# Four-layer transformer block on one core: attention staged two units ahead, an unrolled output loop, and WKV totals and seams moved from VectorE to GpSimd and ScalarE

## The chip, the cores and the metric

One program on one core of a Trainium2 chip. The metric is the device time of one execution in microseconds; lower is better. The engines are named as the profile names them: PE (TensorE), DVE (VectorE), ACT (ScalarE), POOL (GpSimd) and SP (the queue that issues the transfers).

## What is computed

Four residual sub-layers, all in float32, on x of 4 sequences x 512 tokens x 256 channels (2048 tokens):

```python
x = x + _L0_attn_ref(_layernorm(x), wq, wk, wv, wo)      # 32 query heads, 8 key heads of 8, rotary, causal softmax
x = x + _L0_ffn_ref(_layernorm(x), ...)                  # 8 experts, top 2 of sigmoid scores, 2 shared experts
x = x + _L1_attn_ref(_layernorm(x), ...)                 # RWKV-6: token mixing, data-dependent decay, WKV, group norm
x = x + _L1_ffn_ref(_layernorm(x), ...)                  # 16 experts, top 2 of softmax, shared expert
```

The part of the third that matters here is the recurrence over time, with one decay per token and channel:

```python
decay = jnp.exp(-jnp.exp(w))
def step(S, inp):
    r_t, k_t, v_t, d_t = inp
    kv = k_t[..., :, None] * v_t[..., None, :]
    y = jnp.einsum('bhj,bhji->bhi', r_t, S + u[None, :, :, None] * kv)
    return (d_t[..., None] * S + kv, y)
```

## The kernel before

P is 128, B is 4 (sequences), ST is 4 (token tiles of 128 in a sequence), DC is 2 (halves of the 256 channels). X, the residual, stays on chip from start to end. The program is a row of stages with a barrier between two of them, and inside a stage each engine runs its own list of instructions in order, tied to the others by semaphores. The stages: attention projections, attention groups, attention output, the first mixture of experts (shared part, routed part, first sums), RWKV, the second mixture.

**Projections** (`attention_projections`, L164). Eight units U of two token tiles each. For a unit, DVE normalises the tiles (`normalise`, L254), PE transposes them (`turn_rows`, L356), ACT copies the transposed tiles out (`xT_out`, L318), PE multiplies them with the weights (`project`, L364), DVE applies the rotary tables (`rotate`, L264 and L268), POOL adds the two rotated terms (L229), and ACT and DVE split the sum into three bf16 parts (`part_out` L330, `first_rest` L275, `last_part` L281). `values_out` (L323) copies the value columns out of the same bank. `statistics(b)` (L238 to L243) makes mean and variance of a sequence when its X has landed, ACT takes the root. DVE's order in a turn of its loop is: normalise(U+1), statistics in every second turn, rotate(U), first_rest(U-1), last_part(U-2). PE's is: turn_rows(U+1), project(U). The SP list loads X of sequence 0, the identity, the weights, cos, sin, then X of sequences 1 to 3.

**Output** (`attention_output`, L651). Eight half sequences of two tiles. `lay` (L674) copies the heads together on DVE, PE transposes (L709), ACT copies out (L697), PE multiplies with wo (L718), DVE adds to X and makes statistics (`add`, L680 and L685). `pairs` (L151) writes the order for DVE, ACT and PE: first(0), first(1), second(0), then a hardware loop over the sequences with first, second, first, second. On DVE the result is lay(k+1), add(k), lay(k+2), add(k+1): lay(k+2) stands behind add(k) and is issued only when add(k) is through. On PE it is turn(k+1), project(k), turn(k+2), project(k+1).

**First sums** (`FirstSums`, L1109). After the routed experts the two expert rows of each token are read back (`load`, L1125, four transfers for sequence 0) and added to X with their weights (`combine`, L1136), then statistics (L1140, L1143). `combine` waits for all four transfers. Sequences 1 to 3 are read and combined inside the RWKV stage; their buffers are those of the second `tot`, z, V and G.

**RWKV** (`rwkv`, L1482 on). `front(b)` makes the mixes and projections of a sequence, `back(b)` the recurrence, norm, gate and output; `WEAVE` interleaves front(b+1) with back(b) on every engine. POOL begins the stage by clearing five tiles (L1591 to L1594): both R, A, hi and a column of xs; DVE and PE wait for all five before anything else. The recurrence of a tile of 128 tokens goes by seven levels n with half lengths h = 1, 2, 4 ... 64. At each level and for each half q of the channels:

- PE multiplies K with the later halves of R into a bank (L2026, eight matmul records), once R and K of the level before are scaled (`rl_made`, `rr_made`, `kl_made`);
- POOL multiplies the bottom rows of R by the decay totals (L1636), DVE the top rows (L1741) and K (L1743), each after the bank is filled;
- DVE multiplies neighbouring totals into the totals of the next level (L1748), from 256 elements at level 0 to 4 at level 6, waiting for POOL's and PE's readers;
- DVE copies the level's seams from the bank into A under a mask (L1755, `copy_predicated`, 512 elements).

Then PE transposes K (`kT`), ACT copies it out (L1845), and PE multiplies A, V, R and the state (L2048, L2050, L2058).

Of the kernel before, what the change touches and what calls it, by code (L numbers as in the profile page):

```python
# [150 lines left out]
def pairs(engine, first, second):  # L151

    first(0, 0)
    first(0, 1)
    second(0, 0)
    with engine.Fori(1, B) as b:
        first(b, 0)
        second(b - 1, 1)
        first(b, 1)
        second(b, 0)  # L160
    second(B - 1, 1)
# [489 lines left out]
def attention_output(nc, X, W, consts, heads, halves):  # L651
# [4 lines left out]
    with ExitStack() as stack:  # L656
# [11 lines left out]
        def _(dve):  # L668
# [18 lines left out]
            pairs(dve, lay, add)  # L687
# [3 lines left out]
        def _(act):  # L691
# [7 lines left out]
            pairs(act, turned_out, lambda b, half: None)  # L699

        @block.tensor
        def _(pe):
# [19 lines left out]
            pairs(pe, turn, project)  # L722
# [386 lines left out]
class FirstSums:  # L1109

    def __init__(self, shop, X, y, weight, ln):
# [9 lines left out]
    def load(self, sp, b, tiles):  # L1121

        for t, tile in enumerate(tiles):
            self.pair[ST * b + t] = tile
            sp.dma_start(tile, pair_of(self.y, ST * b + t)).then_inc(self.paired[b], 16)  # L1125

    def combine(self, dve, b):
# [367 lines left out]
def rwkv(nc, X, W, consts, ln):  # L1495
# [24 lines left out]
    with ExitStack() as stack:  # L1520
# [790 lines left out]
```

## Time and profile before

| | us |
|---|---|
| median of 3 runs | 1607.91 (1604.89 to 1613.38) |
| the profiled execution | 1608.61 |
| its span, first to last instruction | 1606.9 |
| granted TensorE clock, mean over the span | 0.924 of full |

| engine | busy us | share of the span | instructions |
|---|---|---|---|
| PE | 1357.5 | 84% | 6951 |
| DVE | 735.5 | 46% | 1712 |
| POOL | 485.9 | 30% | 635 |
| ACT | 483.4 | 30% | 1027 |

Stages by the start of their first instructions: projections 0 to 75, attention groups to 403, output to 437, first mixture to 978 (its last 12 us are the first sums), RWKV to 1349, second mixture to 1607. The table of engines is an average over all of them. To learn what a change in one stage can give, read that stage alone, and in it the engine that is never idle, or the wait that ends last.

### The profile page before, as it was taken

Reading aid. Unit: us, or ns where it says so; the run is one execution under the profiler, and the core shown is the slowest. Engines: PE = TensorE matmul, PEld = TensorE weight load, DVE = VectorE, ACT = ScalarE, POOL = GpSimd, SP = SyncE. Lnnn points to the kernel's source line nnn. Section 1 sums busy time; section 2 is a strip of 40 time slices with the busy share of each in tenths; the row PEclk is TensorE's granted clock in tenths of the full one; section 3 lists DMA queues with packets and bytes.
Section 4 is the critical chain, followed back from the end, with each engine's and each line's share of the span. In section 5 each row is a group of like instructions: output and inputs, shape, how many; then the busy total and the mean of one; then the engine's idle time right before and its main releaser. Section 6 shows DMA issues by size and latency. Waiting matters only on the chain. (4 is left out here: it accounts for less than half of the span.)

```text
span 1606.9 us, 22240 instructions
## 1 busy us (share of the span) xinstructions
PE 1357.5 (84%) x6951; PEld 850.1 (53%) x6952; DVE 735.5 (46%) x1712; ACT 483.4 (30%) x1027; POOL 485.9 (30%) x635
## 2 busy tenths in 40 slices
PE   5489999999589999899999991978887874889992
PEld 2245555554446545566666660555555563446661
DVE  5657777774542111022222224585858574522224
ACT  2337776776220111112221220303130302013332
POOL 2213333333006000022222211343333321445673
PEclk8759999999989999999999995999999977999996
DMA  3022222220092000101111106200000003302335
GB/s 105 7 74 55 53 56 66 53 55 4 15 399 89 1 0 13 55 30 36 37 35 39 33 27 200 109 0 1 1 0 1 1 1 101 74 17 78 95 96 180
DMA packets 48268, 92.10 MB, mean 57 GB/s; under 512 B 12700, under 2 KB 25180, under 8 KB 46044
## 3 DMA queue, kind: packets, MB, share of 16 engines
q1 hardware_dynamic: 37884, 68.50, 13.6%
q0 software_dynamic: 10304, 22.59, 4.7%
q8 instruction: 43, 0.70, 0.2%
q14 instruction: 37, 0.30, 0.1%
HBM read 69.09 MB, written 21.97 MB: 57 GB/s over the span
## 5 line engine op out<-in xcount | busy, mean ns | idle before, releaser
L523 DVE TENSOR_REDUCE attn_neg<-attn_bank_s 128x1 f32<-128x384 f32 (+3 forms) x352 | 206.0, 637 | 89.8 <-PE attn_bank_s L596 81.5
L551 ACT ACTIVATE attn_PT<-attn_bank_e 128x512 f32<-128x512 f32 (+1 forms) x352 | 181.2, 565 | 94.4 <-PE attn_bank_e L610 82.1
L1358 PE MATMUL m0r_gu<-m0w_up,m0r_xgT 128*128 x468 | 176.4, 527 | 0.0
L594 PE MATMUL attn_bank_s<-attn_KT,attn_QT 72*128 72x384 bf16 (+3 forms) x512 | 144.4, 317 | 5.6 <-DMA attn_KT<-attn_q 5.6
L1079 PE MATMUL m0s_gu<-m0s_XT,m_w_shared_gu 128*128 (+1 forms) x320 | 140.3, 599 | 3.9 <-DMA m_w_shared_d<-m_shared_d 3.9
L752 POOL DMA_INDIRECT m_xg<-m_xn,m_token x86 | 82.7, 962 | 183.4 <-DVE m_token L1009 102.0
L610 PE MATMUL attn_bank_e<-attn_QT,attn_KT 75*128 75x256 bf16 (+3 forms) x512 | 129.5, 307 | 2.2 <-DMA attn_QT<-attn_m 1.6
L1358 PEld LDWEIGHTS m0r_gu<-m0w_up,m0r_xgT 128*128 128x128 f32 x468 | 86.9, 192 | 78.1 <-issue 76.1
L491 POOL TENSOR_SCALAR_AFFINE_SELECT attn_PT<-attn_PT 128x512 f32<-128x512 f32 x128 | 81.2, 634 | 153.4 <-ACT attn_PT L551 153.4
L1314 DVE TENSOR_TENSOR m0r_h<-m0r_silu,m0r_gu 128x640 f32<-128x640 f32 x39 | 32.0, 822 | 179.5 <-ACT m0r_silu L1279 179.5
L596 PE MATMUL attn_bank_s<-maskq,identb 128*128 128x128 bf16 x512 | 104.4, 229 | 0.0
L1079 PEld LDWEIGHTS m0s_gu<-m0s_XT,m_w_shared_gu 128*128 128x128 f32 x320 | 61.4, 193 | 79.8 <-issue 75.4
L1241 POOL DMA_INDIRECT m_y<-m0r_y,m_row x39 | 38.3, 983 | 207.4 <-ACT m0r_y L1287 207.4
L2026 PE MATMUL rwkv_bank<-rwkv_R,rwkv_K 128*128 128x128 f32 x448 | 71.2, 315 | 28.2 <-DVE rwkv_K L1743 28.2
L626 PE MATMUL attn_bank_o<-attn_PT,attn_values 128*32 128x512 f32 (+3 forms) x1024 | 91.3, 451 | 0.9 <-ACT attn_PT L551 0.7
L2026 PEld LDWEIGHTS rwkv_bank<-rwkv_R,rwkv_K 128*128 128x128 f32 x448 | 63.8, 221 | 37.0 <-issue 36.9
L1636 POOL TENSOR_TENSOR rwkv_R<-rwkv_R,rwkv_tot 64x256 f32<-64x256 f32 x56 | 48.2, 865 | 111.4 <-PE rwkv_bank L2026 110.6
L1038 ACT ACTIVATE m0s_silu<-m0s_gu 128x512 f32<-128x512 f32 x40 | 23.9, 597 | 175.6 <-PE m0s_gu L1079 175.6
L594 PEld LDWEIGHTS attn_bank_s<-attn_KT,attn_QT 72*128 72x128 bf16 x512 | 51.9, 101 | 44.0 <-DVE attn_neg L523 33.4
L1088 PE MATMUL m0s_ybank<-m_w_shared_d,m0s_work 128*128 128x256 f32 x320 | 70.1, 380 | 6.0 <-DVE m0s_work L979 6.0
L979 DVE TENSOR_TENSOR m0s_work<-m0s_silu,m0s_gu 128x512 f32<-128x512 f32 x40 | 27.5, 688 | 103.3 <-ACT m0s_silu L1038 103.3
L1279 ACT ACTIVATE m0r_silu<-m0r_gu 128x640 f32<-128x640 f32 x39 | 27.4, 703 | 155.0 <-PE m0r_gu L1358 155.0
(305 smaller groups left out, 2357.7 us busy)
## 6 DMA issues: line engine op xcount, KB each, us to landing
m0w_up<-m_up SPq DMA_DIRECT2D x8, 1280.0 KB, 16.9
attn_QT<-attn_q SPq DMA_DIRECT2D x48, 192.0 KB
m1w_up<-m_up SPq DMA_DIRECT2D x4, 1408.0 KB, 15.6
m1r_pair<-m_y SPq DMA_DIRECT2D x16, 256.0 KB, 3.7
attn_q<-attn_SQ SPq DMA_DIRECT2D x16, 240.0 KB, 2.4
m_w_down_early<-m_down SPq DMA_DIRECT2D x4, 768.0 KB, 26.5
m_w_down_early<-m_down SPq DMA_DIRECT2D x4, 704.0 KB
m_w_shared_gu<-m_shared_gu SPq DMA_DIRECT2D x2, 1280.0 KB, 7.6
```

Of the source, the lines that this page charges most:

```text
L491: pool.affine_select(diagonal, diagonal, [[0, REP], [1, P]], ALU.is_ge, zero, base=0, channel_multiplier=-1).then_inc(s["p_masked"], 1)
L523: dve.tensor_reduce(neg[:, g % 2].rearrange("p (a i) -> p a i", i=ST)[:, a0:a1, i], by_head(bank_s[at % BANKS_S], a1 - a0, (i + 1) * P), A ...
L551: act.activation(PT[:, (ST * g + j) % PTS, a0 * width:a1 * width], bank_e[at % BANKS_E][:, 0:(a1 - a0) * width], ACT.Exp, scale=SCALE).the ...
L594: pe.matmul(bank[:, at0:at0 + width], QT[0:STACK, m % RING, a, half, i * P:(i + 1) * P], KT[0:STACK, m % RING, half, 0:width], start=True, ...
L596: mm = pe.matmul(bank[:, at0 + width - P:at0 + width], identb[:], maskq[:], start=False, stop=True)
L610: mm = pe.matmul(bank[:, at0:at0 + width], KT[:, m % RING, half, j * P:(j + 1) * P], QT[:, m % RING, a, half, j * P:S], start=True, stop=True)
L626: mm = pe.matmul(bank_o[32 * a:32 * a + 32, n * P:S], values[:, g, n, :], PT[:, (ST * g + n) % PTS, a * width:(a + 1) * width], start=n == ...
L752: pool.indirect_dma_start(out=route["xg"][:, j % AHEAD, :], out_offset=None, in_=d["xn"], in_offset=bass.IndirectOffsetOnAxis(route["token ...
L1079: mm = pe.matmul(gu[0:n, 2 * (c % 2) + half, :], wgu[:, dc, col:col + n], rhs, start=dc == 0, stop=dc == DC - 1)
L1088: mm = pe.matmul(ybank[t % 2][:, 0:D], hT[0:n, c, t * P:(t + 1) * P], wd[0:n, c, :], start=c == 0, stop=c == NS - 1)
L1358: mm = pe.matmul(gu[:, i, 0:n], xgT[:, u % 2, c * P:(c + 1) * P], W["up"][:, bass.ds(e, 1), c, col:col + n].rearrange("p a n -> p (a n)"), ...
L2026: mm = pe.matmul(bank[:, t * P:(t + 1) * P], K[:, q, t * P:(t + 1) * P], right, start=True, stop=True)
```

## The change

1. Projections: DVE normalises two units ahead (normalise(U+2) in the turn of rotate(U)); ACT copies the values before the first part; statistics and roots move with it; SP loads sin behind X of sequence 1.
2. Output: `pairs` and its hardware loop are gone; all eight halves are written out. DVE now has lay(k+2) in front of add(k). PE's order is the same as before.
3. First sums of sequence 0: one semaphore for each of the four transfers, and tile by tile: both products and the statistics of a tile before the next tile.
4. RWKV, clearing: POOL clears only hi and the column of xs. ACT clears R and A by a copy of the identity with scale 0 (two activations for each R, one for A), the first R after xs, the rest after hi. The waits for `zeros` move to the first reader; DVE, PE and ACT wait for the five `cleared` before the levels of sequence 0.
5. RWKV, totals: the product of neighbouring totals (L1748) goes from DVE to POOL, right behind POOL's product on R of the same level and half.
6. RWKV, seams: for levels 4, 5 and 6 (`BY_ACT = 4`) DVE no longer copies under a mask; ACT copies the 4, 2 or 1 rectangles of the level (16, 32 or 64 rows by 128, 256 or 512 elements). PE waits for the seams of levels 3 to 6 before it uses A.

```diff
-            sp.dma_start(sin[:], W["c_sin"]).then_inc(s["tables_loaded"], 16)
             for b in range(1, B):
+                if b == 2:
+                    sp.dma_start(sin[:], W["c_sin"]).then_inc(s["tables_loaded"], 16)
                 sp.dma_start(X[:, ST * b:ST * (b + 1), :], W["x_view"][b]).then_inc(ln["loaded"][b], 16)
...
             statistics(0)
             normalise(0)
+            normalise(1)
+            statistics(1)
             for U in range(UNITS2 + 2):
-                if U + 1 < UNITS2:
-                    if (U + 1) % 2 == 0:
-                        normalise(U + 1)
-                    else:
-                        normalise(U + 1)
-                        if U // 2 + 1 < B:
-                            statistics(U // 2 + 1)
+                if U + 2 < UNITS2:
+                    normalise(U + 2)
+                    if U % 2 == 1 and (U + 3) // 2 < B:
+                        statistics((U + 3) // 2)
                 if U < UNITS2:
                     rotate(U)
...
             xT_out(0)
+            root_of(1)
             for U in range(UNITS2 + 1):
                 if U + 1 < UNITS2:
                     xT_out(U + 1)
-                    if (U + 1) % 2 == 1 and U // 2 + 1 < B:
-                        root_of(U // 2 + 1)
+                if U + 2 < UNITS2 and U % 2 == 1 and (U + 3) // 2 < B:
+                    root_of((U + 3) // 2)
                 if U < UNITS2:
+                    values_out(U)
                     part_out(U, 0)
-                    values_out(U)
...
-            pairs(dve, lay, add)
+            lay(0, 0)
+            lay(0, 1)
+            for b in range(B):
+                for half in range(2):
+                    if 2 * b + half + 2 < 2 * B:
+                        lay(b + 1, half)
+                    add(b, half)
...
-            pairs(pe, turn, project)
+            turn(0, 0)
+            for b in range(B):
+                for half in range(2):
+                    following = 2 * b + half + 1
+                    if following < 2 * B:
+                        turn(following // 2, following % 2)
+                    project(b, half)
...
+        for t, T in enumerate(tiles if b == 0 else ()):
+            dve.wait_ge(self.paired_first[t], 16)
+            for k in range(2):
+                if k:
+                    dve.wait_ge(self.summed, 2 * t + 1)
+                dve.scalar_tensor_tensor(X[:, T, :], self.pair[T][:, k * D:(k + 1) * D], self.weight[:, T, k:k + 1],
+                                         X[:, T, :], ALU.mult, ALU.add).then_inc(self.summed, 1)
+            dve.wait_ge(self.summed, 2 * t + 2)
+            dve.bn_stats(self.halves[:, T, :], X[:, T, :]).then_inc(self.halved, 1)
...
-            for i in range(2):
-                pool.memset(Rs[i][:], 0.0).then_inc(s["zeros"], 1)
-            pool.memset(A[:], 0.0).then_inc(s["zeros"], 1)
...
                         pool.tensor_tensor(v, v, block_totals(tot, bottom, 64, q, n, 0, h),
                                            ALU.mult).then_inc(s["rr_made"], 1)
+                        if n:
+                            pool.wait_ge(s["rl_made"], UP + m - DC + 1)
+                            pool.wait_ge(s["kl_made"], UP + m - DC + 1)
+                        settle("tot_made", m + 1)
+                        cur = tot[:, q, n % 2, 0:S // h].rearrange("p (n two) -> p n two", two=2)
+                        pool.tensor_tensor(tot[:, q, (n + 1) % 2, 0:S // (2 * h)], cur[:, :, 0], cur[:, :, 1],
+                                           ALU.mult).then_inc(s["tot_made"], 1)
...
-                        if n:
-                            dve.wait_ge(s["rr_made"], UP + m - DC + 1)
+                        if 0 < n < BY_ACT:
                             read(dve, b, ("a", n - 1, q))
-                        cur = tot[:, q, n % 2, 0:S // h].rearrange("p (n two) -> p n two", two=2)
-                        dve.tensor_tensor(tot[:, q, (n + 1) % 2, 0:S // (2 * h)], cur[:, :, 0], cur[:, :, 1],
-                                          ALU.mult).then_inc(s["tot_made"], 1)
-
+
+                        if n >= BY_ACT:
+                            continue
...
+            def clear_other_head(R):
+
+                for a, rows in ((1, top), (0, bottom)):
+                    act.activation(R[rows, :, :, a, :].rearrange("p q t n -> p (q t) n"),
+                                   ident[rows, :].unsqueeze(1).to_broadcast([64, DC * ST, P]),
+                                   ACT.Copy, scale=0.0).then_inc(s["cleared"], 1)
...
+                for n, h in enumerate(LEVELS):
+                    for q in range(DC if n >= BY_ACT else 0):
+                        key = ("a", n, q)
+                        read(act, b, ("a", BY_ACT - 1, q))
+                        filled(act, b, key)
+                        data = bk[key][:].rearrange("p (x n) -> p x n", n=64)
+                        into = A[:, q].rearrange("p t a n -> p (t a) n")
+                        for i in range(64 // h):
+                            rows = slice(2 * h * i, 2 * h * i + h)
+                            act.activation(into[rows, :, 2 * h * i + h:2 * h * (i + 1)], data[rows, :, h * i:h * (i + 1)],
+                                           ACT.Copy).then_inc(s["placed"] if i < 64 // h - 1 else bk.reads(key), 1)
                     yield
```

## Rows read from the trace of the kernel before

**Rows 1.** Stretches: length, busy us and (instructions) per engine, granted clock, DMA share, GB/s.
```profile
11.88:75.00 63.12, 33.22 (x84) 17.46 (x82) 43.03 (x124) 20.18 (x63) 14.87 (x17) 0.79 0.04 13
...
403.20:436.70 33.50, 20.48 (x96) 15.99 (x96) 15.45 (x48) 5.71 (x16) 0.00 (x0) 0.95 0.00 0
1124.30:1151.90 27.60, 19.58 (x110) 14.78 (x111) 27.54 (x57) 1.67 (x3) 10.32 (x13) 0.93 0.00 1
```
**Rows 2.** Waits in 10 to 74: engine, line, releaser, us, times, longest.
```profile
DVE proj_turned L264 <- PE proj_bank_p L364: 18.7, 12, 3.1
```
**Rows 3.** Timeline, projections: start, length, engine, line, operation, count, idle before.
```profile
11.88 1.41 DVE L238 BATCH_NORM_STATS2 proj_stats<-X 128x6 f32<-128x256 f32 x4 [3.19 <-DMA X<-L_attn_x]
...
42.22 1.11 PE L356 MATMUL proj_bank_x<-ident,proj_xn 128*128 128x128 f32 x4 [3.64 <-DVE proj_xn L254]
...
72.13 1.69 DVE L281 TENSOR_TENSOR attn_heads<-proj_rest,attn_heads 128x320 bf16<-128x320 f32 x4
```
**Rows 4.** Timeline, output.
```profile
413.82 0.71 PE L709 MATMUL attn_out_bank_t<-ident,attn_out_ao 128*128 128x128 f32 x4 [1.50 <-DVE attn_out_ao L674]
...
417.91 0.65 PE L709 MATMUL attn_out_bank_t<-ident,attn_out_ao 128*128 128x128 f32 x4 [1.65 <-DVE attn_out_ao L674]
...
430.38 3.62 PE L718 MATMUL attn_out_bank_y<-wo,attn_out_aoT 128*128 128x256 f32 x16
...
434.38 0.74 DVE L685 BATCH_NORM_STATS2 halves<-X 128x6 f32<-128x256 f32 x2
```
**Rows 5.** One tile's instructions (first sums): ns min/median/max, first to last start, landing.
```profile
L1136 DVE SCALAR_TENSOR_TENSOR X<-m0r_pair,m_weight,X x8: 476/476/484, 971.0 to 973.7; 128x256 f32<-128x256 f32 x8
L1125 SPq DMA_DIRECT2D m0r_pair<-m_y x4: 326/432/434, 965.5 to 966.8; - x4
...
DMA to landing us min/median/max: 2.6/3.4/4.1
```
**Rows 6.** Timeline, start of RWKV.
```profile
990.96 3.25 DVE L1136 SCALAR_TENSOR_TENSOR X<-rwkv_tot,m_weight,X 128x256 f32<-128x256 f32 x8 [4.21 <-DMA rwkv_tot<-m_y]
...
1005.24 0.59 ACT L1845 ACTIVATE rwkv_hi<-rwkv_bank 32x512 f32<-32x512 f32 x1 [2.33 <-PE rwkv_bank L1922]
...
1011.35 0.59 ACT L1845 ACTIVATE rwkv_tw<-rwkv_bank 64x512 f32<-64x512 f32 x1 [5.53 <-PE rwkv_bank L1922]
```
**Rows 7.** Groups in 1120 to 1153, one sequence's levels: count, busy us, mean ns, idle.
```profile
L1755 DVE COPY_PREDICATED rwkv_A<-rww_mask,rwkv_bank 128x512 f32<-128x512 int32 x14 | 12.2, 868 | 0.0
L1636 POOL TENSOR_TENSOR rwkv_R<-rwkv_R,rwkv_tot 64x256 f32<-64x256 f32 x14 | 11.9, 855 | 30.0 <-PE rwkv_bank L2026 30.0
...
L1748 DVE TENSOR_TENSOR rwkv_tot<-rwkv_tot 128x256 f32<-128x256 f32 (+6 forms) x14 | 5.4, 385 | 0.0
```
**Rows 8.** Timeline, levels 3 to 5 of the last sequence.
```profile
1297.96 0.63 POOL L1636 TENSOR_TENSOR rwkv_R<-rwkv_R,rwkv_tot 64x256 f32<-64x256 f32 x1 [0.85 <-PE rwkv_bank L2026]
1298.01 0.86 DVE L1743 TENSOR_TENSOR rwkv_K<-rwkv_K,rwkv_tot 128x256 f32<-128x256 f32 x1
1298.80 0.17 DVE L1748 TENSOR_TENSOR rwkv_tot<-rwkv_tot 128x32 f32<-128x32 f32 x1
1298.90 0.69 DVE L1755 COPY_PREDICATED rwkv_A<-rww_mask,rwkv_bank 128x512 f32<-128x512 int32 x1
...
1299.01 1.13 PE L2026 MATMUL rwkv_bank<-rwkv_R,rwkv_K 128*128 128x128 f32 x8 [1.13 <-DVE rwkv_K L1743]
1299.50 0.41 DVE L1741 TENSOR_TENSOR rwkv_R<-rwkv_R,rwkv_tot 64x256 f32<-64x256 f32 x1
...
1302.79 0.40 DVE L1741 TENSOR_TENSOR rwkv_R<-rwkv_R,rwkv_tot 64x256 f32<-64x256 f32 x1
```
**Rows 9.** POOL's largest product of two tiles: ns min/median/max.
```profile
L1616 POOL TENSOR_TENSOR rwkv_xf<-rwkv_tmp,rwkv_xs x40: 1084/1092/2140, 1007.2 to 1270.5; 128x512 f32<-128x512 f32 x40
```
**Rows 10.** ACT's copies out of a bank by form, ns min/median/max.
```profile
L1845 ACT ACTIVATE rwkv_V<-rwkv_bank x16: 383/383/385, 1028.4 to 1269.2; 128x256 f32<-128x256 f32 x16
...
L1845 ACT ACTIVATE rwkv_K<-rwkv_bank x8: 597/597/597, 1017.1 to 1253.8; 128x512 f32<-128x512 f32 x8
```

More of the change, by code:

```diff
@@ L148, in attention @@
         attention_output(nc, X, W, consts, heads, ln["halves"])
[L151 to L161, printed above, removed]
 def attention_projections(nc, X, W, consts, ln, heads, values):
@@ L697, in turned_out @@
                     act.activation(aoT[:, t, :], bank_t[t][:, 0:D], ACT.Copy).then_inc(s["aoT_made"], 1)
-            pairs(act, turned_out, lambda b, half: None)
+            for b in range(B):
+                for half in range(2):
+                    turned_out(b, half)
         @block.tensor
@@ L720, in project @@
                     mm.then_inc(s["y_psum"], 1)
-            pairs(pe, turn, project)
+            turn(0, 0)
+            for b in range(B):
+                for half in range(2):
+                    following = 2 * b + half + 1
+                    if following < 2 * B:
+                        turn(following // 2, following % 2)
+                    project(b, half)
 AHEAD = 4
@@ L1116, in __init__ @@
         self.paired = [shop.sem(f"paired_of{b}") for b in range(B)]
+        self.paired_first = [shop.sem(f"paired_first{t}") for t in range(ST)]
         self.summed, self.halved, self.aggr_made, self.veps_made, self.root_made, self.rstd_made = (
@@ L1124, in load @@
             self.pair[ST * b + t] = tile
-            sp.dma_start(tile, pair_of(self.y, ST * b + t)).then_inc(self.paired[b], 16)
+            sp.dma_start(tile, pair_of(self.y, ST * b + t)).then_inc(self.paired[b] if b else self.paired_first[t], 16)
     def combine(self, dve, b):
@@ L1130, in combine @@
         tiles = range(ST * b, ST * (b + 1))
-        dve.wait_ge(self.paired[b], 16 * ST)
-        for k in range(2):
+        if b:
+            dve.wait_ge(self.paired[b], 16 * ST)
+        for t, T in enumerate(tiles if b == 0 else ()):
[7 more added lines that the diff above has]
+            dve.bn_stats(self.halves[:, T, :], X[:, T, :]).then_inc(self.halved, 1)
+        for k in range(2 if b else 0):
             for t, T in enumerate(tiles):
@@ L1137, in combine @@
                                          X[:, T, :], ALU.mult, ALU.add).then_inc(self.summed, 1)
-        for t, T in enumerate(tiles):
+        for t, T in enumerate(tiles if b else ()):
             dve.wait_ge(self.summed, 2 * n + ST + t + 1)
@@ L1440 @@
 LEVELS = [1 << i for i in range(7)]
+BY_ACT = 4
 PAIR = 2
@@ L1659, in _ @@
         def _(dve):
-            dve.wait_ge(s["zeros"], UP + 5)
             def front(b):
@@ L1679, in front @@
                     read(dve, b, ("xT", t))
+                if b == 0:
+                    dve.wait_ge(s["zeros"], UP + 2)
                 dve.tensor_tensor(dx[:], xs[:, :, 0:S], xs[:, :, 1:S + 1], ALU.subtract).then_inc(s["dx_made"], 1)
@@ L1857, in front @@
                                    ACT.Copy).then_inc(bk.reads(key), 1)
+                if b == 0:
+                    clear_other_head(Rs[0])
                 yield
                 yield
+                if b == 0:
+                    act.wait_ge(s["zeros"], UP + 2)
                 move(("lo",), lo[:], S, ACT.Tanh)
                 move(("hi",), hi[0:D_MIX], S, ACT.Tanh, rows=slice(0, D_MIX))
+                if b == 0:
+                    clear_other_head(Rs[1])
+                    columns = [P, DC * ST * PAIR, P]
+                    act.activation(A[:].rearrange("p q t a n -> p (q t a) n"), ident[:].unsqueeze(1).to_broadcast(columns),
+                                   ACT.Copy, scale=0.0).then_inc(s["cleared"], 1)
                 yield
@@ L1893, in back @@
                 move = mover(b)
-                for _ in range(NL):
+                if b:
+                    read(act, b - 1, ("out", ST - 1))
+                else:
+                    act.wait_ge(s["cleared"], UP + 5)
+                for n, h in enumerate(LEVELS):
[9 more added lines that the diff above has]
+                                           ACT.Copy).then_inc(s["placed"] if i < 64 // h - 1 else bk.reads(key), 1)
                     yield
@@ L2015, in back @@
                 pe.wait_ge(s["r_made"], UP + 2 * DC * (b + 1))
+                if b == 0:
+                    pe.wait_ge(s["cleared"], UP + 5)
                 for n, h in enumerate(LEVELS):
@@ L2033, in back @@
                 yield
-                for q in range(DC):
-                    read(pe, b, ("a", NL - 1, q))
+                for n in range(BY_ACT - 1, NL):
+                    for q in range(DC):
+                        read(pe, b, ("a", n, q))
                 pe.wait_ge(s["rl_made"], UP + DC * NL * (b + 1))
```

4 lines of the change are left out of this document (2 added, 2 removed).

## The prediction, made before the changed kernel was run

> **What bounds the kernel now.** The stages are parted by barriers, so a gain in one is a gain of the whole, and each is read alone. I read the table of stretches first (which engine is never idle), then the waits of the stages that the change touches, then their timelines for what stands in front of the late instruction.
>
> Projections: from 11.88 us to the barrier at 75 DVE is busy 43.03 of 63.12 us and PE 33.22, at a granted clock of 0.79 [rows 1]. No engine is full; it is a loop of waits. DVE's one large wait is 18.7 us for PE's projection [rows 2], and PE in turn stood 3.64 us before a transpose, waiting for DVE's normalised rows [rows 3]. Those rows are issued by DVE one unit ahead only, behind the parts of older units, and project(U) stands behind turn_rows(U+1) on PE.
>
> Output: DVE 15.45 and PE 20.48 of 33.50 us [rows 1]. From one transpose group to the next is 417.91 - 413.82 = 4.1 us, and PE waits 1.65 us before it for `lay` [rows 4], which stands behind `add`.
>
> RWKV levels: from the first to the last seam of a sequence DVE is busy 27.54 of 27.60 us, PE 19.58, POOL 10.32, ACT 1.67 [rows 1]. Here DVE is the bound, and the sequence after it cannot start its recurrence earlier.
>
> **Projections.** Nothing is removed; the order changes. With rows normalised two units ahead, turn_rows(U+1) finds its input, and project(U) is done while DVE works on unit U-1. What is late next is DVE itself. Its work from 11.88 on is 43.03 us [rows 1] and does not change. The statistics of sequence 1 begin when its X has landed, at 11.88 [rows 3]; sin now lands behind it, so X is perhaps 1 us earlier, but rotate(0) now also waits for statistics, root and two more normalised tiles: I take the two as even. DVE without a stall would end at 11.88 + 43.03 = 54.9, where it now ends at 72.13 + 1.69 = 73.8 [rows 3], 18.9 us earlier. Against that stands the drain: the last unit goes rotate, POOL, ACT, DVE, ACT, DVE with nothing else to do, some 2 us. PE's 33.22 us lie below DVE's 43; only at half clock throughout would they be 33.22 x 0.79 / 0.5 = 52 us and bind (rival b). values_out ahead of part_out frees the bank earlier and costs nothing. I take -17, with -8 (PE at half clock most of the time) and -20 as ends. SP's list only swaps two loads; X of sequences 2 and 3 come behind sin as before.
>
> **Output.** lay(k+2) is issued before add(k), so turn(k+2) never waits for it. PE becomes the bound: a half costs 3.62 / 2 = 1.81 us of projection and about 0.5 of transposes (0.65 with the fill) [rows 4], 2.3 us against 4.1. Seven such steps give 7 x 1.8 = 12.6 if PE were never held; but the last two projections already run back to back [rows 4], and the first one starts as late as now, so five to six steps gain: -8.5, with -6 and -9.5 as ends. DVE's 15.45 / 8 = 1.9 us a half fits below 2.3. The hardware loop goes too; its cost is in the 4.1.
>
> **First sums.** The four reads are issued from 965.5 to 966.8 and land 2.6 to 4.1 us later [rows 5]: the first at about 968.1, the last at 970.9, when DVE begins now. Per tile two products of 0.48 and statistics (1.41 / 4 = 0.35 [rows 3]) with the waits between them make 1.4 us, so three tiles (4.2 us) fill the 2.8 us of the landings. DVE ends 4 x 1.4 = 5.6 us after 968.1, at 973.7, against 975.4 now (970.9 + 8 x 0.41 + 4 x 0.33). -1.5, ends 0 and -2.2.
>
> **RWKV, clearing.** POOL's five clears ahead of everything look like 7 us on the path. They are not: DVE, released, does the first rows and then stands 4.21 us until 990.96 for the transfer of the next sequence's pairs, which SP issues in its own time [rows 6]. So 0. The clears on ACT are covered too: by the slope between its copies of 256 and 512 elements, 0.83 ns an element with 0.17 us fixed [rows 10], the second R (2 x 1.02) and A (1.87) take 3.9 us behind 1005.24 + 0.59, to 1009.7, and the next ACT instruction is due at 1011.35 [rows 6]. If that cover were gone, tw, and with it the decay, would be late by up to 3.9 us, once.
>
> **RWKV, seams.** DVE loses six masked copies a sequence, 0.60 us each from start to next start (1298.90 to 1299.50) [rows 8]: 3.6 us. ACT gets fourteen copies, at 128, 256, 512 elements 0.28, 0.38, 0.60 us (the first by the slope) [rows 10]: 4 x 0.28, 2 x 0.38, 0.60, for two halves 5.0 us, over three levels of 2.6 to 3.3 us, on an engine with 1.67 us of work there. It does not hold the banks: a bank is needed again two levels later. PE needs A only after kT, and there is a projection between.
>
> **RWKV, totals.** DVE loses 14 products a sequence, 5.4 us in the trace [rows 7], part of which is hindrance: K takes 0.86 us where POOL's product runs beside it [rows 8], while R, of as many elements, takes 0.41 alone; 0.45 us for a POOL product of 0.63. The cost of the product on POOL isn't shown. From 0.63 for 256 elements [rows 8] and 1.08 for 512 [rows 9]: 0.18 fixed and 1.8 ns an element, so 0.63, 0.41, 0.29, 0.24, then about 0.2 for the levels, 2.2 us a half, 4.3 a sequence. The part above the fixed 0.18 hinders DVE: 0.45, 0.23, 0.11, 0.06 and little, 1.8 us a sequence. Unhindered totals on DVE cost 0.34 (scaled from R's spacing) down to 0.1 (0.17 long at level 3 [rows 8]), about 2.6 us. So moving them nets 0.8.
>
> The Trainium skill bears on this: SBUF — State Buffer, its section "SBUF: two separate sides", says that GpSimd and VectorE share a port pair as an exclusive lock, and that a VectorE instruction with two SBUF inputs is blocked for the whole of a GpSimd instruction that reads SBUF. K's 0.86 us agrees in kind. By that rule the 4.3 us of POOL products would cost DVE up to 4.3, against 2.6 saved; the case is a rival below.
>
> What then bounds levels 4 to 6? DVE has R, K and one hindrance, 2 x (0.33 + 0.33 + 0.45) = 2.2 us. The loop of one half: PE starts 0.14 after K (1298.87 to 1299.01), 1.13 for the matmuls, 0.1 to release, R 0.33, K 0.41, hindrance 0.45: 2.56 us, against 3.29 now (1299.50 to 1302.79) [rows 8]. POOL: 2 x (0.63 + 0.2), below it. Gain 3 x 0.65 = 1.9 of the 3.6. Levels 0 to 3 stay bound by DVE and give 0.5. Sum 2.4 a sequence, four times: -9.5. Ends: +2 (the port, or ACT late at the end of the sequence) and -20 (all of 5.4 and 3.6 less what the loop holds back, 5 a sequence).
>
> **Rivals.**
> (a) *The totals give nothing and the port eats part of the seams.* Each POOL product blocks DVE for its whole length: 4.3 - 2.6 = 1.7 us a sequence lost, 1.9 won. Levels 0, the rest -27: 1608.6 - 27 = 1582. For: K's 0.86. Against: POOL's products are often held up themselves (0.855 mean against 0.63 [rows 7, 8]), so the harm is shared.
> (b) *The projections stay a loop of waits.* PE, at 0.79 of its clock now [rows 1], stays low and paces rotate: 52 us of PE and the drain from 11.88 on end near 66 where the barrier's last work is now at 73.8; gain 8 instead of 17: 1581. For: PE's clock. Against: with shorter gaps nothing in the rows says that it would fall.
> (c) *Larger:* the levels run at PE's pace of 2 x 1.13 + gaps as soon as DVE is freed: -20, total 1608.6 - 47 = 1561. For: DVE's share of 27.54 in 27.60. Against: the loop of 2.56.
> (d) *Slower: POOL becomes the bound of the levels.* Each level needs R's product (0.855) and a total T of both halves on POOL in order, and DVE's next R waits for the total. A level lasts 27.6 / 7 = 3.94 us now; it must grow by 27 / 28 = 0.96 to 4.9 to eat what the other stages bring, so T must pass 1.6 us in the mean. POOL's product of 512 elements takes 1.08 and 2.14 at the worst [rows 9]; at 2.14 a level would be 6.0, the kernel 1608.6 - 27 + 28 x 2.05 = 1639. Against: the largest total has 256 elements, the mean 73.
> (e) *The order changes do nothing*, since something that no row shows (a transfer, a bank) paces them: only the levels remain, 1599. Against: rows 2 and 4 name the wait.
>
> **How the numbers follow.** -17 - 8.5 - 1.5 - 9.5 = -36.5. Against the profiled execution, 1608.6, that is 1572; the median of the runs is 1607.9, 0.7 lower, so 1572 stands for both. Chances: forecast 0.50, (a) 0.17, (b) 0.15, (c) 0.10, (d) 0.02, (e) 0.06. The range 1556 to 1588 takes in (a), (b), (c) and the ends of the terms that can fall together; it leaves (d), (e) and the doubled ends out. Faster by over 0.5% (about what a measurement of this kernel can tell from no change), that is below 1600, holds for all but (d) and the upper part of (e): faster 0.95, same 0.03, slower 0.02.
>
> **What would show it.** Projections: the barrier at 56 to 60 instead of 75, DVE's wait for PE below 5 us, busy as before. Output: transposes 2.3 us apart, 25 us in place of 33.5. First sums: DVE's first product at 968, not 971. RWKV start: its first product on the next sequence still waits for the transfer. Levels: DVE's stretch 25 us for 27.6, with idle time in levels 4 to 6 before R, waiting for PE; POOL's totals 0.63 falling to 0.2. It is wrong if ACT's small copies take over 0.4 us each, if the totals take over 1 us, or if PE's clock in the projections falls.

## The result, and the profile after

The changed kernel takes 1555.78 us in the median of 4 runs (1551.64 to 1558.85), the kernel before beside it 1609.04 (4 runs, 1604.89 to 1613.38): ratio 0.9667, 95% interval 0.9632 to 0.9703, 53 us faster. A second set on a chip with the experiments (r1 below) gave 1555.58 and 0.9689 (0.965 to 0.9728). The profiled execution took 1557.0 us, span 1555.3, at a clock of 0.933. The prediction was 1572, range 1556 to 1588: the sign and the direction of every changed stage are right, the gain is 53 instead of 36.5, and the median stands 0.2 us below the range.

Where the time went, stage by stage (from the first instruction of a stage to the first of the next, in the two profiled executions):

| stage | before | after | difference | forecast |
|---|---|---|---|---|
| start and projections | 75.0 | 54.1 | -20.9 | -17 |
| attention groups (code unchanged) | 328.9 | 326.3 | -2.6 | 0 |
| output | 32.8 | 22.9 | -9.9 | -8.5 |
| first mixture up to its sums | 528.8 | 529.8 | +1.0 | 0 |
| first sums | 12.8 | 11.1 | -1.7 | -1.5 |
| RWKV | 371.6 | 353.2 | -18.4 | -9.5 |
| second mixture | 257.0 | 258.0 | +1.0 | 0 |

The stretches of the changed kernel that answer to [rows 1]; the columns are the same, and the third is again the levels of sequence 1:

```profile
11.90:54.06 42.16, 27.09 (x85) 15.16 (x83) 40.36 (x115) 20.26 (x64) 15.23 (x16) 0.88 0.06 19
380.35:403.20 22.85, 19.66 (x96) 16.98 (x96) 14.96 (x48) 5.49 (x16) 0.00 (x0) 0.90 0.00 0
1084.13:1109.20 25.07, 19.89 (x111) 13.82 (x112) 22.11 (x37) 6.52 (x18) 14.00 (x26) 0.93 0.00 1
```

In the projections DVE is now busy 40.4 of 42.2 us, so it is the bound, as the sum assumed. In the output PE is, with 19.7 of 22.9. In the levels DVE has fallen from full to 22.1 of 25.1 us, and no engine is full over that stretch.

**Projections.** From the timeline of DVE and, last, the groups of instructions with their idle time (the row that answers to [rows 2]):

```profile
9.65 1.41 DVE L226 BATCH_NORM_STATS2 proj_stats<-X 128x6 f32<-128x256 f32 x4 [0.97 <-DMA X<-L_attn_x]
...
12.67 0.48 DVE L252 TENSOR_TENSOR proj_turned<-proj_bank_p,cos 128x320 f32<-128x320 f32 x1
...
51.19 1.68 DVE L269 TENSOR_TENSOR attn_heads<-proj_rest,attn_heads 128x320 bf16<-128x320 f32 x4
...
L252 DVE TENSOR_TENSOR proj_turned<-proj_bank_p,cos 128x320 f32<-128x320 f32 x16 | 7.7, 480 | 0.4 <-PE proj_bank_p L352 0.4
```

DVE's wait for PE has fallen from 18.7 us to 0.4. The statistics of sequence 1 begin at 9.65 us, not 11.88 [rows 3]; sin no longer lands ahead of that X, which is the likely reason. The last work ends at 51.19 + 1.68 = 52.87.

**Output.** PE's timeline, against [rows 4]:

```profile
385.46 0.60 PE L705 MATMUL attn_out_bank_t<-ident,attn_out_ao 128*128 128x128 f32 x4
385.90 1.89 PE L714 MATMUL attn_out_bank_y<-wo,attn_out_aoT 128*128 128x256 f32 x8
387.63 0.60 PE L705 MATMUL attn_out_bank_t<-ident,attn_out_ao 128*128 128x128 f32 x4
...
396.73 3.62 PE L714 MATMUL attn_out_bank_y<-wo,attn_out_aoT 128*128 128x256 f32 x16
```

A transpose group comes every 387.63 - 385.46 = 2.17 us, with no wait in front of it. Before, the same five steps (from the second transpose group at 409.92 us to the last at 429.83) took 3.98 us each in the mean.

**First sums.** The read is issued at 933.03; DVE, against [rows 5], no longer waits for the fourth landing:

```profile
933.03 1.75 SPq L1128 DMA_DIRECT2D m0r_pair<-m_y  x4
935.69 1.00 DVE L1141 SCALAR_TENSOR_TENSOR X<-m0r_pair,m_weight,X 128x256 f32<-128x256 f32 x2 [8.46 <-DMA m0r_pair<-m_y]
...
941.17 0.36 DVE L1156 BATCH_NORM_AGGREGATE mean_var<-m0r_in_halves 128x2 f32<-128x6 f32 x4
```

The first product starts 2.66 us after the issue, where it was 5.5 (971.0 - 965.5 [rows 5]), and a tile takes 1.37 us.

**RWKV, clearing.** DVE still stands for the next sequence's pairs, 11.9 us after the stage began at 944.1 (12.7 before [rows 6]):

```profile
956.01 3.25 DVE L1149 SCALAR_TENSOR_TENSOR X<-rwkv_tot,m_weight,X 128x256 f32<-128x256 f32 x8 [9.32 <-DMA rwkv_tot<-m_y]
```

**RWKV, levels.** Groups of one sequence's levels (1084.13 to 1109.2; answers to [rows 7]): name, count, busy us, mean ns, idle before with what ended it:

```profile
L1762 DVE TENSOR_TENSOR rwkv_K<-rwkv_K,rwkv_tot 128x256 f32<-128x256 f32 x14 | 9.8, 697 | 0.0
L1772 DVE COPY_PREDICATED rwkv_A<-rww_mask,rwkv_bank 128x512 f32<-128x512 int32 x8 | 7.9, 988 | 0.0
L1760 DVE TENSOR_TENSOR rwkv_R<-rwkv_R,rwkv_tot 64x256 f32<-64x256 f32 x14 | 7.2, 513 | 2.3 <-PE rwkv_bank L2073 2.3
...
L1647 POOL TENSOR_TENSOR rwkv_R<-rwkv_R,rwkv_tot 64x256 f32<-64x256 f32 x13 | 10.5, 808 | 8.5 <-PE rwkv_bank L2073 7.4 <-POOL rwkv_tot L1654 1.0
...
L1654 POOL TENSOR_TENSOR rwkv_tot<-rwkv_tot 128x256 f32<-128x256 f32 x1 | 0.7, 675 | 0.1
...
L1654 POOL TENSOR_TENSOR rwkv_tot<-rwkv_tot 128x8 f32<-128x8 f32 x2 | 0.4, 202 | 0.3 <-POOL rwkv_R L1647 0.3
...
L1940 ACT ACTIVATE rwkv_A<-rwkv_bank 16x128 f32<-16x128 f32 (+2 forms) x14 | 4.8, 345 | 12.8 <-PE rwkv_bank L2073 12.6
```

And levels 5 and 6 of the last sequence in time, against [rows 8]:

```profile
1251.08 0.42 DVE L1760 TENSOR_TENSOR rwkv_R<-rwkv_R,rwkv_tot 64x256 f32<-64x256 f32 x1 [0.21 <-PE rwkv_bank L2073]
...
1251.14 0.84 POOL L1647 TENSOR_TENSOR rwkv_R<-rwkv_R,rwkv_tot 64x256 f32<-64x256 f32 x1 [0.17 <-PE rwkv_bank L2073]
1251.42 0.84 DVE L1762 TENSOR_TENSOR rwkv_K<-rwkv_K,rwkv_tot 128x256 f32<-128x256 f32 x1
1252.15 0.20 POOL L1654 TENSOR_TENSOR rwkv_tot<-rwkv_tot 128x8 f32<-128x8 f32 x1 [0.17 <-POOL rwkv_R L1647]
...
1252.41 2.29 PE L2073 MATMUL rwkv_bank<-rwkv_R,rwkv_K 128*128 128x128 f32 x16 [0.26 <-DVE rwkv_K L1762]
...
1253.57 0.42 DVE L1760 TENSOR_TENSOR rwkv_R<-rwkv_R,rwkv_tot 64x256 f32<-64x256 f32 x1 [0.15 <-PE rwkv_bank L2073]
```

Level 5 lasts 1253.57 - 1251.08 = 2.49 us (3.15 before; level 4 went from 3.29 [rows 8] to 2.31), and PE's matmuls fill 2.29 of it: DVE now waits for PE, 0.15 to 0.21 us in front of R. From the first R to the last of a sequence it is 21.6, 23.2, 23.2 and 20.6 us, before 26.3, 26.1, 26.0 and 25.6: 15.4 us in all, where the sum had 9.5. The other 3 us of the stage's 18.4 lie outside the levels and are not located.

The two sequences of 23.2 us differ from the first, of 21.6, in one level. Level 0 of sequence 0 and of sequence 1, in the same columns as above:

```profile
1007.81:1012.90 5.09, 4.96 (x18) 2.25 (x19) 4.82 (x8) 2.36 (x3) 1.45 (x2) 1.00 0.00 0
1084.13:1090.87 6.74, 6.61 (x18) 2.58 (x19) 4.80 (x7) 1.19 (x2) 1.46 (x2) 0.75 0.00 0
```

The work is the same, and PE is busy for nearly all of either; the granted clock is 1.00 in one and 0.75 in the other, and that is 1.65 us. Before, sequences 0 to 2 all had 5.1 us there; in the changed kernel's profile two of them have 6.74, in r1's too, in r5's, whose levels are the old ones, all three, and in r7's and r8's none. So some 3 us of a profile's stage can be this alone, and what decides it stays open.

### The profile page after: what moved, and what is told of

The parts are those of the page before. It is cut to its first block and busy times, and to the rows that moved or that the text cites. A ratio compares the mean times of both kernels' runs of the same rounds, so it can differ in the third digit from the quotient of the medians.

```text
span 1555.3 us, 22259 instructions
## 1 busy us (share of the span) xinstructions
PE 1343.1 (86%) x6951; PEld 841.7 (54%) x6952; DVE 716.1 (46%) x1632; ACT 508.6 (33%) x1088; POOL 499.4 (32%) x688
## 5 line engine op out<-in xcount | busy, mean ns | idle before, releaser
L1040 ACT ACTIVATE m0s_silu<-m0s_gu 128x512 f32<-128x512 f32 x40 | 23.9, 598 | 177.1 <-PE m0s_gu L1081 177.1
L2073 PE MATMUL rwkv_bank<-rwkv_R,rwkv_K 128*128 128x128 f32 x448 | 64.5, 292 | 18.3 <-DVE rwkv_K L1762 17.8
L1292 ACT ACTIVATE m0r_silu<-m0r_gu 128x640 f32<-128x640 f32 x39 | 27.5, 704 | 155.1 <-PE m0r_gu L1371 155.1
L981 DVE TENSOR_TENSOR m0s_work<-m0s_silu,m0s_gu 128x512 f32<-128x512 f32 x40 | 27.5, 687 | 104.9 <-ACT m0s_silu L1040 104.9
L1627 POOL TENSOR_TENSOR rwkv_xf<-rwkv_tmp,rwkv_xs 128x512 f32<-128x512 f32 x40 | 48.3, 1229 | 78.0 <-DVE rwkv_tmp L1719 67.3
L2073 PEld LDWEIGHTS rwkv_bank<-rwkv_R,rwkv_K 128*128 128x128 f32 x448 | 57.0, 199 | 27.6 <-issue 26.9
```

What stands on the lines that cost most here:

```text
L2073: mm = pe.matmul(bank[:, t * P:(t + 1) * P], K[:, q, t * P:(t + 1) * P], right, start=True, stop=True)
```

## The experiments

All ratios are to the kernel before on the same chip. r1 to r4 share one set of runs of it (1607.03, 7 runs), r5 to r8 another (1604.73, 9 runs).

### r1 to r4: which of the two edits in the levels pays

r1 is the changed kernel again. r2 puts the totals' product back on DVE, r3 the seams, r4 both.

```diff
 r2 and r4, on POOL:
...
-                        pool.tensor_tensor(tot[:, q, (n + 1) % 2, 0:S // (2 * h)], cur[:, :, 0], cur[:, :, 1],
-                                           ALU.mult).then_inc(s["tot_made"], 1)
 r2 and r4, on DVE, after K:
+                        if n:
+                            dve.wait_ge(s["rr_made"], UP + m - DC + 1)
...
+                        dve.tensor_tensor(tot[:, q, (n + 1) % 2, 0:S // (2 * h)], cur[:, :, 0], cur[:, :, 1],
+                                          ALU.mult).then_inc(s["tot_made"], 1)
 r3 and r4:
-BY_ACT = 4
+BY_ACT = 7
```

> The changed kernel once more, as the yardstick for the three beside it. Both theories expect 1556 (ratio 0.967 to the kernel before). If the 2.6 us that the unchanged attention groups lost in its first profile are an effect of the change, they are there again; if they are chance, the stage is back within 1 us of the 329 us of before.

> The changed kernel with the products of neighbouring totals back on VectorE; the seams stay on ScalarE. Theory A (the totals' products cost VectorE nothing once they are on GpSimd, since GpSimd's work falls beside the masked copies, which it does not hinder): 7 to 9 us slower than the changed kernel, 1564. Theory B (the price that I forecast: a net 0.8 us a sequence): 3 us slower, 1559. Theory C (the port: moving the totals lost time, the seams won all): faster than the changed kernel, 1550.

> The changed kernel with all seven levels' seams copied under the mask on VectorE; the totals stay on GpSimd. Theory A (each edit gives about half of the 17 us of the levels): 7 to 10 us slower, 1565. Theory B (my forecast: seams are 1.6 to 1.9 us a sequence): 7 us slower, 1563. Theory C (the seams carry all): 17 us slower, 1573.

> Both edits of the levels undone, everything else of the change kept. All theories: levels as before, so 17 us slower than the changed kernel, 1573. If the two single runs add up to less than this, either edit alone gives part of what the other gives (the loop through TensorE binds); if to more, one needs the other.

| | median us | ratio (interval) | RWKV stage | mean ns of K, R on DVE |
|---|---|---|---|---|
| before | 1607.0 | | 371.6 | 554, 490 |
| r1, changed | 1555.58 | 0.9689 (0.965 to 0.9728) | 355.2 (353.2 in the first profile) | 728, 499 (692, 509 in the first profile) |
| r2, totals on DVE | 1560.58 | 0.9713 (0.9674 to 0.9752) | 358.9 | 654, 473 |
| r3, seams on DVE | 1558.49 | 0.9707 (0.9668 to 0.9746) | 356.0 | 553, 546 |
| r4, both on DVE | 1573.04 | 0.9786 (0.9746 to 0.9827) | 372.0 | 545, 485 |

Undoing the totals costs 5.0 us, undoing the seams 2.9, undoing both 17.5. So the edits are worth 17.5 together, and either one alone brings 12.5 to 14.5 of it. r2's 5.0 lies between its theories A (7 to 9) and B (3), r3's 2.9 below all three of its own (7 or more), and r4 came out as expected. r4 also bears on the clearing: with both levels' edits gone and the clears still on ACT the stage takes 372.0 us, as before.

Where each edit pays shows when the levels are parted. Time from the first R of a level to that of the next (for level 6 to its last R), added over the four sequences, from the profiles:

| us | level 0 | levels 1 to 3 | levels 4 to 6 |
|---|---|---|---|
| before | 20.9 | 48.0 | 35.2 |
| r4, both on DVE | 22.5 | 50.2 | 33.4 |
| r2, only the seams moved | 22.5 | 48.0 | 23.9 |
| r3, only the totals moved | 21.8 | 41.7 | 29.3 |
| r1, both moved | 23.6 | 42.4 | 24.2 |
| changed, first profile | 23.6 | 41.1 | 24.1 |

Equal code differs by some 2 us here (before and r4). In levels 1 to 3 the totals give 8.5 us alone and 5.6 beside the seams; the seams' own 2.2 is no more than equal code differs by. In levels 4 to 6 the seams alone give 9.5 us, the totals alone 4.1, and both together 9.2: there the totals bring nothing once the seams are gone. What stops it is PE. Level 5 of the last sequence in r2, with the totals still on DVE:

```profile
1258.56 0.42 DVE L1753 TENSOR_TENSOR rwkv_R<-rwkv_R,rwkv_tot 64x256 f32<-64x256 f32 x1
...
1259.89 2.32 PE L2071 MATMUL rwkv_bank<-rwkv_R,rwkv_K 128*128 128x128 f32 x16 [0.18 <-DVE rwkv_K L1755]
...
1261.06 0.42 DVE L1753 TENSOR_TENSOR rwkv_R<-rwkv_R,rwkv_tot 64x256 f32<-64x256 f32 x1
```

1261.06 - 1258.56 = 2.50 us, with 2.3 of matmuls, as in the changed kernel.

A second effect is seen in the late levels: what stands on DVE beside POOL's product of R. In r4, level 4 of the last sequence (DVE's order for one half is R, K, total, seam, and POOL's product falls beside K or beside the seam):

```profile
1258.81 0.63 POOL L1647 TENSOR_TENSOR rwkv_R<-rwkv_R,rwkv_tot 64x256 f32<-64x256 f32 x1 [0.85 <-PE rwkv_bank L2071]
1258.86 0.85 DVE L1755 TENSOR_TENSOR rwkv_K<-rwkv_K,rwkv_tot 128x256 f32<-128x256 f32 x1
...
1260.34 0.41 DVE L1753 TENSOR_TENSOR rwkv_R<-rwkv_R,rwkv_tot 64x256 f32<-64x256 f32 x1
1260.67 0.41 DVE L1755 TENSOR_TENSOR rwkv_K<-rwkv_K,rwkv_tot 128x256 f32<-128x256 f32 x1
...
1261.07 0.87 POOL L1647 TENSOR_TENSOR rwkv_R<-rwkv_R,rwkv_tot 64x256 f32<-64x256 f32 x1 [1.63 <-PE rwkv_bank L2071]
1261.09 0.71 DVE L1770 COPY_PREDICATED rwkv_A<-rww_mask,rwkv_bank 128x512 f32<-128x512 int32 x1
```

K lasts 0.85 us where POOL's product of R starts beside it and 0.41 where that product comes later; the masked copy, whose data come from a bank, lasts 0.71 beside the same product and is not lengthened (0.69 elsewhere). In r3, seams on DVE, totals on POOL:

```profile
1251.11 0.86 POOL L1647 TENSOR_TENSOR rwkv_R<-rwkv_R,rwkv_tot 64x256 f32<-64x256 f32 x1 [0.32 <-PE rwkv_bank L2073]
...
1252.18 0.44 DVE L1762 TENSOR_TENSOR rwkv_K<-rwkv_K,rwkv_tot 128x256 f32<-128x256 f32 x1
...
1252.54 0.70 DVE L1772 COPY_PREDICATED rwkv_A<-rww_mask,rwkv_bank 128x512 f32<-128x512 int32 x1
```

There POOL's product falls beside the copy, and K is 0.44. Take the copy off DVE (the changed kernel, r2) and POOL's product falls beside K instead: K goes back to 0.84, so DVE gives up 0.4 of the 0.7 us that the copy's removal frees. Little of this is paid in time, since PE's 2.3 us leave at most 0.2 of a 2.5 us level. Levels 4 and 5 are 3.2 to 3.3 us in r4, 2.9 in r3, 2.1 to 2.6 in r2 and 2.4 to 2.5 in r1.

### r8: is K's 0.84 us POOL's doing?

r8 multiplies the lower half of R on DVE too in levels 4 to 6, so that POOL has only the totals there.

```diff
+                        if n >= BY_ACT:
+                            dve.wait_ge(*r_lower(b, n - 1, q))
+                            v = r_halves(R, bottom, q, 1, h)
+                            dve.tensor_tensor(v, v, block_totals(tot, bottom, 64, q, n, 0, h),
+                                              ALU.mult).then_inc(s["rd_made"], 1)
                         v = K[:, q, :].rearrange("p (t n two i) -> p t n two i", t=ST, two=2, i=h)[:, :, :, 0, :]
```

> The changed kernel, in levels 4 to 6 with the lower half of R multiplied on VectorE too, so that GpSimd has only the totals there. Theory A (K's 0.84 us in these levels, against 0.41 to 0.48 elsewhere, is hindrance by GpSimd's product beside it): K falls to about 0.45, three products of 0.42 take the place of 0.42 + 0.84, levels stay at 2.4 to 2.6 us, total within 2 us of 1555.6. Rival B (K is long by its own form in these levels): K stays 0.84, each level 0.8 us longer, 12 levels: 1565.

1558.87 us, ratio 0.9711 (0.9681 to 0.9741), RWKV stage 353.4. Level 5:

```profile
1249.76 0.42 DVE L1767 TENSOR_TENSOR rwkv_R<-rwkv_R,rwkv_tot 64x256 f32<-64x256 f32 x1 [0.32 <-PE rwkv_bank L2086]
1249.80 0.43 POOL L1661 TENSOR_TENSOR rwkv_tot<-rwkv_tot 128x8 f32<-128x8 f32 x1 [1.54 <-PE rwkv_bank L2086]
...
1250.21 0.42 DVE L1771 TENSOR_TENSOR rwkv_R<-rwkv_R,rwkv_tot 64x256 f32<-64x256 f32 x1
1250.66 0.43 DVE L1774 TENSOR_TENSOR rwkv_K<-rwkv_K,rwkv_tot 128x256 f32<-128x256 f32 x1
```

K is 0.43, with the same form and in the same level: its 0.84 was POOL's product beside it, and rival B (1565) falls. Three undisturbed products occupy DVE as long as two with the hindrance did (3 x 0.42 against 0.42 + 0.84), but the levels did not stay at 2.4 to 2.6 us: levels 4 and 5 last 2.7 to 2.9, and levels 4 to 6 add up to 27.1 us in the four sequences where r1 has 24.2. That is 3 us, and the median is 3.3 us above r1's, not within the 2 us expected, though the intervals of the ratios overlap. The stage is no longer than in the changed kernel because level 0 is short in all four sequences here (20.3 us, against 23.6, which is the clock). POOL's total of 8 elements lasts 0.43 us here where it lasts 0.20 in the changed kernel: it starts 0.04 us after DVE's first product, and this time POOL is held and DVE is not.

### r5 to r7: the stages one by one

r5 is the kernel before with the projections' hunks alone, r6 with the output's alone. r7 is the changed kernel with the output unrolled but DVE in its old order:

```diff
             lay(0, 0)
-            lay(0, 1)
             for b in range(B):
                 for half in range(2):
-                    if 2 * b + half + 2 < 2 * B:
-                        lay(b + 1, half)
+                    following = 2 * b + half + 1
+                    if following < 2 * B:
+                        lay(following // 2, following % 2)
                     add(b, half)
```

> The kernel before with the projections' new order alone. Theory A (the stages are independent, and the attention groups' 2.6 to 4.3 us less in every run with the change belong to the projections, since TensorE leaves 1.2 GHz about 38 us into that stage instead of 44): stage end at 54 instead of 75, groups 325 us instead of 329, total 1607 - 21 - 3.5 = 1582. Rival B (the groups' part is chance or belongs to another edit): groups 329, total 1586. My prediction's -17 alone would be 1590.

> The kernel before with the output stage unrolled and rows laid one half further ahead, alone. Theory A: output stage 22.9 instead of 32.8 us, groups unchanged at 329, total 1607 - 10 = 1597. Rival B: the groups' shortening comes with this edit (their code is followed by another stage): 1593.

> The changed kernel with the output stage unrolled but VectorE in its old order (add before the lay two halves ahead). It parts the hardware loop from the order. Theory A (the order was the wait: PE waits for lay, which stands behind add): halves about 3.8 us apart, stage 31 us, total 1555.6 + 8 = 1563. Rival B (the loop's own cost made most of the 4.1 us): halves near 2.5 us, total 1557.

r5: 1584.19 us, ratio 0.9862 (0.9836 to 0.9888), 20.5 less than before; the stage ends at 54.4 and the groups take 328.6, as rival B had it. Its profile is the slowest of its runs (1591.56, the others up to 1584.34). r6: 1595.25, ratio 0.9933 (0.9912 to 0.9954), 9.5 less, between theory A (1597) and rival B (1593); the output stage takes 23.3. r7: 1566.49, ratio 0.9751 (0.9721 to 0.9782), 10.9 above r1, which ran on the other chip; where theory A had 8; the output stage takes 32.6, where it had 31 and where 32.8 is the old one. PE's timeline of r7:

```profile
387.95 0.66 PE L705 MATMUL attn_out_bank_t<-ident,attn_out_ao 128*128 128x128 f32 x4 [1.37 <-DVE attn_out_ao L662]
388.45 1.89 PE L714 MATMUL attn_out_bank_y<-wo,attn_out_aoT 128*128 128x256 f32 x8
391.71 0.66 PE L705 MATMUL attn_out_bank_t<-ident,attn_out_ao 128*128 128x128 f32 x4 [1.37 <-DVE attn_out_ao L662]
```

The halves are 3.76 us apart and PE waits for `lay` again. So nearly the whole gain came of the order of DVE's list: of 3.98 - 2.17 = 1.8 us a half, 1.6 went with the order and 0.2 with the hardware loop. The loop's five times 0.2 us do not show in r7's stage because its start was 1.0 us longer (6.98 us to the second transpose group, 5.99 before): PE's first eight projections took 3.50 us there, 2.42 before. The parts add up within some 3 us: 20.5 + 9.5 + 17.5 + 1.7 for the first sums (read from the two profiles; no run has that edit alone) is 49.2, against 51.5 (r1) and 53.

The 2.6 us of the attention groups are there again in r1 (324.6 us against 328.9), but they went neither with the projections (r5: 328.6 us) nor with any edit that could touch them: the stage takes 324.3 in r6, 324.6 to 325.3 in r1 to r4 and r8, 326.8 in r7. What differs is when the clock rises from 1.2 to 2.4 GHz in this stage. Stretches (length, busy per engine, then clock) of r5, whose stage began at 54.4, and of r6, whose began at 76.0:

```profile
94.40:98.40 4.00, 4.00 (x34) 2.81 (x32) 2.30 (x4) 3.00 (x7) 1.42 (x5) 0.79 0.12 25
...
98.40:102.40 4.00, 4.00 (x43) 1.95 (x41) 2.69 (x7) 2.71 (x6) 1.27 (x2) 1.00 0.24 68
```

```profile
108.00:112.00 4.00, 4.00 (x18) 1.19 (x17) 1.72 (x4) 1.77 (x4) 1.00 (x2) 0.50 0.74 161
112.00:116.00 4.00, 4.00 (x39) 2.35 (x38) 2.59 (x4) 2.26 (x5) 0.83 (x2) 0.92 0.02 4
```

A mean of 0.79 over 4 us is 1.7 us at half and the rest at full clock, so it rises at 96.1 us in r5 and, by the 0.92, at 112.6 in r6: 41.7 and 36.6 us after the stage's start. It is 42 in before and r7, as in r5, and 36 to 38 in the changed kernel, r1 to r4 and r8, with PE full of work ahead of the rise in all of them. Some 5 us at half speed are about 2.5 us of time, more than half of the difference between r5 and r6. Every profile with the rise early has the new output order and every one with it late the old, which comes after this stage; I know no path for that. r6's median gained 9.5 us, which is its output stage alone (32.8 to 23.3), without the 4.6 us of its profile's groups; so it may be chance. With one profile each it stays open.

## Why the prediction was right or wrong

**Projections, forecast -17, measured -20.9 (alone -20.5).** The mechanism held: DVE's wait for PE went from 18.7 to 0.4 us and DVE became the bound. The size was off in two terms. "I take the two as even" of the loads: X of sequence 1 came 11.88 - 9.65 = 2.2 us earlier, and the work added ahead of rotate(0) did not delay it: it ran at 12.67 instead of 13.69. And no run shows the drain of some 2 us that was set against the gain: 9.65 + 43.03 = 52.7, and DVE ended at 52.87, so DVE hardly stood at all. That sin's new place is worth the 2.2 us was not tried by itself. Rival (b) is out: PE's clock rose from 0.79 to 0.88.

**Output, -8.5 against -9.9.** Right in mechanism, confirmed by r7. "Five to six steps gain" 1.8 us was right too: five steps fell from 3.98 to 2.17 us, 9.1 us, and the start to the second transpose group got 0.9 shorter (5.99 to 5.11). Five steps of 1.8 are 9.0, so the -8.5 was set below its own terms. The hardware loop, booked inside the 4.1, is 0.2 us of each step by r7.

**First sums, -1.5 against -1.7.** Right, within 0.2 us. **Clearing, 0.** Right: DVE's first product of the next sequence still waits for the transfer, and r4's stage equals the old one.

**Levels, -9.5 against -18.4 in the stage, 17.5 by r4.** This is the step that failed, in size: 2.4 us a sequence, added up from 1.9 for the seams in levels 4 to 6 and 0.5 for levels 0 to 3. Over four sequences the profiles show 11.1 us in levels 4 to 6 where the forecast had 7.6, and 6.9 in levels 1 to 3 where it had 2; level 0 took 2.7 back, because of the clock. It had three errors.
- "So moving them nets 0.8", of the totals. Alone they bring 14.5 us by r3 and r4, 3.6 a sequence. I had charged POOL's totals against DVE's K (1.8 us a sequence) and credited 2.6. r3 prices both: with the totals on POOL, K stays at 553 ns in the mean (554 before; longer in level 0, 686 against 486 in r4, and shorter in levels 4 to 6, 440 against 483) and R is longer, 546 against 485 in r4, 56 x 0.06 = 3.4 us in the kernel or 0.85 a sequence. And DVE was rid of totals of 374 ns each, 20.9 us in four sequences or 5.2 in one. In levels 1 to 3, where PE's pace is not reached, this brings 8.5 us.
- The loop of 2.56 us for levels 4 to 6 counted one PE run of 1.13 and a hindrance in series; it is 2.3 to 2.5, at PE's pace of 2 x 1.13. It was also taken from one level of 3.29 us, booked as 0.65 gained although 3.29 - 2.56 is 0.73; levels 4 and 5 of the four sequences took 3.15 to 4.02 before. PE's pace is rival (c)'s mechanism for these three levels; its time of 1561 was the nearest of all, and given 0.10.
- The forecast treated seams and totals as parts that add (1.9 + 0.5). They do not: 17.5 together, 5.0 and 2.9 when one alone is undone. Before, DVE was full and each freed microsecond counted; in levels 4 to 6 PE's pace now cuts off the second.

The sign "DVE's stretch 25 us for 27.6" came true by luck: that stretch is sequence 1, whose level 0 took 1.65 us more at the lower clock, and the sequences without that are at 20.6 and 21.6 us from first to last R where it is at 23.2.

A part was right: ACT's seam copies cost 0.27, 0.37 and 0.59 us (forecast 0.28, 0.38, 0.60), POOL's totals 0.78, 0.40, 0.33, 0.26, 0.22, 0.20 (forecast 0.63, 0.41, 0.29, 0.24, 0.2). The costs of ACT's copies and of POOL's totals were good; what they do to DVE and to the loop was not.

The Trainium skill's SBUF — State Buffer, section "SBUF: two separate sides", speaks of the port pair of GpSimd and VectorE as an exclusive lock. The trace agrees: K is issued at 1251.42, POOL's product ends at 1251.98, and K ends 0.28 us after that, at 1252.26; and r8 shows POOL as the one that is held. Rival (a), 1582, still falls, because it lets every total block a DVE product for its whole length. The large ones do lengthen DVE's products: in level 0 of r3 K takes 686 ns against 486 in r4 and R 725 against 532. The small ones, of 0.20 us, start just before K in r3, and K is 0.44 beside them, against 0.41. With K's gain in the late levels the whole is some 0.85 us a sequence, not 4.3.

**Rival (d)**, POOL as the bound: POOL is busy 14.0 of 25.1 us in the levels, and the two halves' totals, 2 x 0.78 us at the largest and 0.68 in the mean, are below the 1.6 that it needed in the mean. Its gaps of 0.17 us between R's product and the total in the late levels mean that it is not far off there; a run that doubles its product was not made. **(e)** is out by r5 and r6, which gained 20.5 and 9.5 us.

**The range.** 1556 missed the median by 0.2. It came of adding terms all off to the same side, and of 2.6 us in a stage that I had booked at nothing; two other stages, also booked at nothing, took 1.0 us more each.

## What to carry to other kernels

Where one engine is at 27.5 of 27.6 us in a loop, freeing it pays until the next engine's pace, so work out that pace, stage of the loop by stage (here PE's 2 x 1.13 us a level, reached in levels 4 to 6 and not in 1 to 3), before pricing the edits, and do not add prices of edits that relieve the same engine in the same place. Where an engine waits for a result behind its own older work, writing the consumer's next input one step further ahead can be worth nearly the whole wait (output 4.0 to 2.2 us a half), and unrolling the loop without the new order was worth 0.2 of that. Which DVE instruction falls beside a POOL product matters to DVE: a seam, which reads a bank, was not lengthened here, K, with both inputs in SBUF, was.

## What the runs showed of the hardware

- A masked copy of 512 elements with data from a bank takes 0.70 us beside POOL's product and alone; a product of 256 elements with both inputs in SBUF takes 0.84 beside it and 0.42 alone. So removing the copy lengthened K, from 553 ns in the mean in r3 to 692 and 728 in the two profiles of the changed kernel.
- The holding goes both ways, by who starts first: POOL's product of R lasts 0.84 us where DVE's R started 0.06 before it (1251.08 and 1251.14 in the changed kernel) and 0.62 where it starts before K; POOL's total of 8 elements takes 0.20 us in the changed kernel and 0.43 in r8, where DVE's products around it keep their 0.42.
- The clock of the attention groups leaves 1.2 GHz after 42 us in three builds and after 36 to 38 in seven, with the same instructions in the stage; the stage took 326.8 to 328.9 us in the first and 324.3 to 326.3 in the others.
- In the same way level 0 of a sequence took 5.1 us at a granted clock of 1.00 and 6.74 at 0.75, in different sequences of one execution.
- The masked copy of 512 elements takes 1.28 us in levels 0 and 1 (runs of 1 and 2 elements) and 0.69 in levels 2 and later: the mean of the eight that are left on DVE is 988 ns, that of the fourteen before was 868 [rows 7]. The change moved six cheap ones.
